# Scores of layer 1 as three products of split halves

## The chip, the cores and the metric

The kernel runs on all 8 cores of one Trainium2 chip. Every core runs the same program on its own half of the queries of one of four batches. A time is the device time, in microseconds, of the slowest core in one execution; lower is better.

## The reference, cut to what matters

Two layers follow each other, each an attention and a feed-forward part beside it: `x = x + attention(layernorm(x)) * silu(ffn(layernorm(x)))`. Layer 0's feed-forward part is a mixture of eight experts, layer 1's a network whose weights are looked up in a table of 16 values. The change touches layer 1's attention alone:

```
c_q  = rmsnorm(x @ w_q_down.T);  q = c_q @ w_q_up.T        # 16 heads, 128 plain + 64 rotated columns each
kv   = x @ w_kv_down.T;          c_kv, k_rope = kv[..., :64], kv[..., 64:]
k    = concat(rmsnorm(c_kv) @ w_k_up, rope(k_rope));       v = rmsnorm(c_kv) @ w_v_up
attn = softmax(causal(concat(q_nope, rope(q_rope)) @ k.T / sqrt(192)))
out  = (attn @ v) @ w_o.T
```

The 64 rotated key columns are the same for all heads. The output is compared in float32.

## The kernel before, in words

**Stages.** The kernel is a row of stages with a barrier between them: `at0`/`at0i` and `hd0` (layer 0's attention), `moe`, `be` (`between`), `hd1` (layer 1's attention, the function `heads` with `layer = 1`) and `fi` (`finish`). Up-projections are folded into the products around them, so that a query of layer 1 is 64 latent rows and 64 rotated rows for each head, and the keys are the same for all heads: `KE` (latent rows 0 to 63, rotated rows 64 to 127, for even heads) and `KO` (the two halves swapped, for odd heads). Both are written in `between` and are 128 rows by 512 columns of F32.

**Split products.** `matmul3` (L74 to L78) makes a product of two numbers that are each kept as two halves, `hi` and `lo` of type F32R, as three products: hi by hi, hi by lo, lo by hi. A `Split` names such a pair; `hi` is a copy to F32R by ScalarE, `lo` the difference, a subtraction on VectorE or POOL (GpSimd). The query products of layer 1 are made in this way already. Its scores are not: `scores` (L793 to L810) makes one F32 product of 128 queries with 256 keys (the first tile, `i = 0`) or 512 keys (`i = 1`), and a bf16 product that adds the causal mask.

**Heads and pairs.** The stage goes over 8 pairs of heads. In pair p each engine goes through its own list, written out by hand, and semaphores tie the lists together:

- TensorE: for the even head `scores(h, 0)`, the query products of pair p + 1 (`queries`: six products for the latent rows, six for the rotated rows), the values of pair p - 2, transposes of earlier probabilities, `scores(h, 1)`, transposes; for the odd head `scores(h, 0)`, transposes, `scores(h, 1)`, transposes. The first scores of a pair wait for `qn_copied` (latent rows written) and `rp_done` (rotated rows written), and for the bank that the exponential of the odd head's first tile has to free.
- ScalarE: for the even head `queries(p + 1)` (L870 to L874: two copies of 64x256 from PSUM into `QE` and `QO`), `exps(h, 0)`, copies of transposed tiles, `exps(h, 1)`; for the odd head `exps(h, 0)`, copies, `lut_high` (one copy of a finished lookup chunk), `exps(h, 1)`. The copy of the pair's last outputs stands in the even head.
- VectorE: for the even head `maxes(h, 0)`, the reciprocal of the head before, `turns(p + 1)` (the rotation: two products with sine and cosine, L935 and L936, and a shuffle, L938), `maxes(h, 1)` and the first level of a lookup selection (L307, 1152 columns); for the odd head `maxes(h, 0)`, the reciprocal, the scaling of outputs, the later levels of the selection, the bits of the next lookup chunk (L277 to L284), `maxes(h, 1)`.
- POOL: for each pair `turns(p + 1)` (L1013 to L1022: two sums of 64x256 that write the rotated rows of `QE` and `QO`), the low half of outputs (L1026), the low half of the lookup chunk (L326), and the eight leaves of the next chunk (L293). Lookup chunks belong to pairs 1 to 6.
- SP sends the inverse sums of each pair to memory and back.

## Time and profile before

| | us |
|---|---|
| median of 2 runs | 431.71 (430.41 to 433.01) |
| the profiled execution | 432.76 |
| its span on the slowest core (core 6) | 430.9 |
| spans of the 8 cores | 424.6 to 430.9 |
| TensorE busy | 346.8 (80%) |
| VectorE busy | 284.8 (66%) |
| ScalarE busy | 217.4 (50%) |
| POOL busy | 210.4 (49%) |

The stage `hd1` runs from about 318 to 403 us of the span. PE is TensorE, PEld its weight loads, DVE VectorE, ACT ScalarE. Busy shares are averages over stages with different limits, so a change in one stage is read from that stage. Instructions that depend on each other across engines show as idle time with a releaser, the instruction that ended it. TensorE's clock has two levels, 1.2 and 2.4 GHz; the profile gives the granted clock of a stretch as a share of the upper one.

### The profile page before, as it was taken

Reading aid. Unit: us, or ns where it says so; the run is one execution under the profiler, and the core shown is the slowest. Engines: PE = TensorE matmul, PEld = TensorE weight load, DVE = VectorE, ACT = ScalarE, POOL = GpSimd, SP = SyncE. Lnnn points to the kernel's source line nnn. Section 1 sums busy time; section 2 is a strip of 40 time slices with the busy share of each in tenths; the row PEclk is TensorE's granted clock in tenths of the full one; section 3 lists DMA queues with packets and bytes.
Section 4 is the critical chain, followed back from the end, with each engine's and each line's share of the span. In section 5 each row is a group of like instructions: output and inputs, shape, how many; then the busy total and the mean of one; then the engine's idle time right before and its main releaser. Section 6 shows DMA issues by size and latency. Waiting matters only on the chain. (4 is left out here: it accounts for less than half of the span.)

```text
span 430.9 us, 5948 instructions; the slowest of 8 cores (424.6 to 430.9 us)
## 1 busy us (share of the span) xinstructions
PE 346.8 (80%) x1772; PEld 248.4 (58%) x1772; DVE 284.8 (66%) x604; ACT 217.4 (50%) x551; POOL 210.4 (49%) x242
## 2 busy tenths in 40 slices
PE   4675886997978978799999796687758979786796
PEld 2563454655645645377777584466446656563595
DVE  2634777598887886303999998679653787887431
ACT  2550255466665666424745545357543664554530
POOL 1504403266868673242969691140202778796200
PEclk9866968899989989889999899969857996989899
DMA  6312100230332110041482705015200000100000
GB/s 161 113 52 84 38 24 4 83 86 3 100 89 97 39 41 19 21 172 30 147 264 51 250 16 174 0 62 173 75 1 0 12 28 27 29 26 14 12 2 24
DMA packets 17126, 28.47 MB, mean 66 GB/s; under 512 B 3172, under 2 KB 9664, under 8 KB 16968
## 3 DMA queue, kind: packets, MB, share of 16 engines
q1 hardware_dynamic: 15080, 26.04, 19.5%
q10 hardware_dynamic: 2016, 2.07, 1.6%
q8 instruction: 14, 0.23, 0.2%
q14 instruction: 16, 0.13, 0.1%
HBM read 27.78 MB, written 0.32 MB: 65 GB/s over the span
## 5 line engine op out<-in xcount | busy, mean ns | idle before, releaser
L293 POOL TENSOR_SCALAR all_lut_leaf<-all_lut_bit,all_lut_steps,all_lut_table 128x288 f32<-128x288 int32 x128 | 80.7, 645 | 28.9 <-DVE all_lut_bits L284 28.0
L879 ACT ACTIVATE hd_probs<-hd_s_ps,hd_negmax 128x128 f32<-128x128 f32 (+2 forms) x96 | 51.7, 543 | 63.8 <-DVE hd_negmax L943 63.1
L943 DVE TENSOR_REDUCE hd_negmax<-hd_s_ps 128x1 f32<-128x128 f32 (+2 forms) x96 | 45.3, 502 | 24.0 <-PE hd_s_ps L807 13.9
L307 DVE COPY_PREDICATED all_lut_leaf<-all_lut_bits,all_lut_leaf 128x1152 f32<-128x1152 uint8 (+2 forms) x48 | 53.6, 1118 | 8.1 <-POOL all_lut_leaf L293 7.5
L823 PE MATMUL hd_t_ps<-all_identity,hd_probs 128*128 128x128 f32 x256 | 41.9, 290 | 16.2 <-ACT hd_probsT L888 15.9
L1022 POOL TENSOR_TENSOR hd_QE<-all_gate,hd_RS 64x512 f32<-64x512 f32 (+1 forms) x16 | 18.1, 1131 | 72.6 <-DVE hd_RS L938 66.6
L823 PEld LDWEIGHTS hd_t_ps<-all_identity,hd_probs 128*128 128x128 f32 x256 | 30.2, 148 | 31.2 <-issue 21.9
L326 POOL TENSOR_TENSOR all_lut_weights_lo<-all_lut_leaf,all_lut_weights_hi 128x288 fp32r<-128x288 f32 x16 | 13.2, 825 | 52.0 <-ACT all_lut_weights_hi L318 52.0
L888 ACT ACTIVATE hd_probsT<-hd_t_ps 128x128 f32<-128x128 f32 (+1 forms) x64 | 25.4, 430 | 21.3 <-PE hd_t_ps L823 21.3
L805 PE MATMUL hd_s_ps<-at0i_KE,hd_QE 128*128 128x128 f32 (+3 forms) x64 | 28.8, 567 | 8.2 <-POOL at0i_KO L1022 5.0
L935 DVE TENSOR_TENSOR hd_RS<-hd_fold_ps,at0i_sin 128x512 f32<-128x512 f32 x16 | 11.0, 685 | 19.3 <-PE hd_fold_ps L78 19.3
L805 PE MATMUL hd_s_ps<-at_KE,hd_QE 128*128 128x256 f32 (+1 forms) x32 | 14.5, 538 | 11.1 <-POOL hd_QO L1022 8.6
L1251 DVE SCALAR_TENSOR_TENSOR moe_UL<-moe_up_ps,moe_b_up,moe_UH 128x512 fp32r<-128x512 f32 x16 | 11.2, 743 | 18.4 <-ACT moe_UH L1204 18.4
L831 PE MATMUL hd_o_ps<-hd_probsT,at0i_V 128*64 128x512 f32 (+3 forms) x128 | 21.0, 474 | 1.4 <-ACT hd_probsT L888 1.4
L805 PE MATMUL hd_s_ps<-at0i_KO,hd_QO 128*128 128x128 f32 (+3 forms) x64 | 21.9, 450 | 0.0
L805 PEld LDWEIGHTS hd_s_ps<-at0i_KE,hd_QE 128*128 128x128 f32 x64 | 13.5, 252 | 11.8 <-issue 10.5
L1022 POOL TENSOR_TENSOR hd_QO<-all_gate,hd_RS 64x512 f32<-64x512 f32 (+1 forms) x16 | 19.3, 1209 | 1.2
L1122 POOL TENSOR_TENSOR moe_lo_up<-at_moe_raw_up,moe_hi_up 128x512 fp32r<-128x512 f32 x8 | 11.2, 1395 | 17.4 <-ACT moe_hi_up L1198 17.4
L1217 ACT ACTIVATE moe_GH<-moe_G 128x512 fp32r<-128x512 f32 x16 | 9.7, 633 | 18.8 <-DVE moe_G L1275 18.7
L879 ACT ACTIVATION_READ_ACCUMULATOR hd_probs<-hd_s_ps,hd_negmax 128x1 f32 x96 | 18.9, 197 | 0.0
L1026 POOL TENSOR_TENSOR head_outputs<-head_outputs_unsplit,head_outputs 128x512 fp32r<-128x512 f32 (+1 forms) x14 | 14.9, 1061 | 8.0 <-ACT head_outputs L894 7.3
L76 PE MATMUL moe_down_ps<-moe_GH,moe_hi_down 128*128 128x512 f32 x32 | 13.8, 432 | 6.1 <-DVE moe_GL L1280 6.1
(307 smaller groups left out, 986.6 us busy)
## 6 DMA issues: line engine op xcount, KB each, us to landing
weights_to_fold<-in_fold SPq DMA_DIRECT2D x8, 640.0 KB, 4.2
at0i_stage_fold<-in_fold SPq DMA_DIRECT2D x8, 448.0 KB, 4.5
at_moe_raw_up<-in_w_up SPq DMA_DIRECT2D x8, 256.0 KB, 4.5
at_moe_raw_gate<-in_w_gate SPq DMA_DIRECT2D x8, 256.0 KB, 4.3
at_moe_raw_down<-in_w_down SPq DMA_DIRECT2D x8, 256.0 KB, 4.1
all_lut_index<-in_index ACTq DMA_DIRECT2D x14, 144.0 KB, 3.1
head_outputs_unsplit<-inv_sums SPq DMA_DIRECT2D x14, 128.0 KB, 3.2
at0i_stage_plain<-in_plain SPq DMA_DIRECT2D x8, 192.0 KB, 4.3
```

The source lines that it names most:

```text
L76: nc.tensor.matmul(out, w_hi, x_hi, start=first, stop=False)
L293: nc.gpsimd.tensor_scalar(g["leaf"][:, i, :], g["bit0"][:], g["steps"][:, i:i + 1], g["table"][:, 2 * i:2 * i + 1], ALU.mult, ALU.add).the ...
L307: nc.vector.copy_predicated(at[:, :, 0, :], mask, at[:, :, gap, :]).then_inc(lut.level_done, 1)
L326: nc.gpsimd.tensor_tensor(g["LL"][:, cols], g["leaf"][:, 0, :], plain(g["LH"][:, cols]), ALU.subtract).then_inc(lut.lo, 1)
L805: nc.tensor.matmul(out, q[:, p % 2, i * P:(i + 1) * P], kk[:, p % st.kbuf, 0:SEES[i] * P], start=True, stop=False)
L823: mm = nc.tensor.transpose(t_ps[i % 2][:, j * P:(j + 1) * P], PR[:, h % BACK, starts[i] + j, :], ident[:])
L831: mm = nc.tensor.matmul(o_ps[e * LAT:(e + 1) * LAT, FIRST[j] * P:NQ], st.V[:, j, :], PT[:, e, j, FIRST[j] * P:NQ], start=j == 0, stop=j == ...
L879: nc.scalar.activation(PR[:, h % BACK, starts[i]:starts[i + 1], :], score(h, i).rearrange("p (j n) -> p j n", j=SEES[i]), ACT.Exp, bias=NM ...
L888: nc.scalar.activation(PT[:, h % 2, 0:SEES[i], i * P:(i + 1) * P], t_ps[i % 2][:, 0:SEES[i] * P].rearrange("p (j n) -> p j n", j=SEES[i]), ...
L943: nc.vector.tensor_reduce(NM[:, h % BACK, i:i + 1], score(h, i), AX.X, ALU.max, negate=True).then_inc(s.max_done, 1)
L1022: nc.gpsimd.tensor_tensor(dst, RM[rows, r % 2, 0:cols], RS[rows, r % 2, 0:cols], ALU.add).then_inc(s.rp_done, 1)
L1026: nc.gpsimd.tensor_tensor(st.outs.lo[:, p, :], scaled(p), plain(st.outs.hi[:, p, :]), ALU.subtract).then_inc(s.o_lo, 1)
```

## The change

The scores of layer 1 become three F32R products each. `QE` and `QO` are kept as `hi` and `lo`, and so are the keys, in `KES` and `KOS`, which lie in memory that is free in this stage. The keys are split once at the start of the stage, by ScalarE (two copies of 128x512) and VectorE (two subtractions). The latent rows of the queries are copied to `hi` by ScalarE as before, and VectorE subtracts for `lo` (`queries_low`, two subtractions of 64x256, behind `turns` in its list and ahead of `maxes(h, 1)`). The rotated rows are summed by POOL in one instruction of 128x256 in place of two of 64x256; ScalarE copies both halves to `hi` (`turned_high`, behind `exps(h, 1)` of the even head), and POOL makes both `lo` in two subtractions. The first scores of a pair also wait for `qn_low`. POOL's former wait for earlier scores moves to ScalarE's `turned_high`.

```diff
...
+        "KEYS1": at("keys1_split", outs - FOLD_BUFS * FOLD1_WIDTH, F32R, FOLD_BUFS * FOLD1_WIDTH),
...
-        QE, QO = k.sb("QE", [P, 2, NQ]), k.sb("QO", [P, 2, NQ])
+        if layer == 0:
+            QE, QO = k.sb("QE", [P, 2, NQ]), k.sb("QO", [P, 2, NQ])
+        else:
+            split = lambda n: Split(*(k.sb(f"{n}{part}", [P, 2, NQ], F32R) for part in ("H", "L")))
+            QE, QO = split("QE"), split("QO")
+            KES, KOS = (Split(*(g["KEYS1"][:, (2 * i + j) * SEQ:(2 * i + j + 1) * SEQ] for j in range(2))) for i in range(2))
...
-        s = k.named("qn_ready qn_copied rp_ready rp_read rp_turned rp_done s_ready max_done exp_done inv_done norm_done "
+        s = k.named("qn_ready qn_copied qn_low keys_hi keys_lo rp_summed rp_high rp_ready rp_read rp_turned rp_done s_ready max_done exp_done inv_done norm_done "
...
                 wait(pe, s.qn_copied, p)
+                if layer == 1:
+                    wait(pe, s.qn_low, p)
...
                     pe.wait_ge(s.rp_done, 2 * NK * (p + 1))
+                    if layer == 1:
+                        pe.wait_ge(s.qn_low, p + 1)
+                        if p == 0:
+                            pe.wait_ge(s.keys_lo, 2)
...
-                q, kk = (QO, KO) if e else (QE, KE)
                 out = score(h, i)
-                nc.tensor.matmul(out, q[:, p % 2, i * P:(i + 1) * P], kk[:, p % st.kbuf, 0:SEES[i] * P], start=True, stop=False)
+                if layer == 0:
+                    q, kk = (QO, KO) if e else (QE, KE)
+                    nc.tensor.matmul(out, q[:, p % 2, i * P:(i + 1) * P], kk[:, p % st.kbuf, 0:SEES[i] * P], start=True, stop=False)
+                else:
+                    q, kk = (QO, KOS) if e else (QE, KES)
+                    matmul3(nc, out, q.hi[:, p % 2, i * P:(i + 1) * P], q.lo[:, p % 2, i * P:(i + 1) * P],
+                            kk.hi[:, 0:SEES[i] * P], kk.lo[:, 0:SEES[i] * P], True, False)
...
             def queries(p):
                 act.wait_ge(s.qn_ready, p + 1)
...
-                nc.scalar.activation(QE[0:LAT, p % 2, :], pj_ps[0][0:LAT, 0:NQ], ACT.Copy)
-                nc.scalar.activation(QO[LAT:P, p % 2, :], pj_ps[0][LAT:P, 0:NQ], ACT.Copy).then_inc(s.qn_copied, 1)
+                qe, qo = (QE, QO) if layer == 0 else (QE.hi, QO.hi)
+                nc.scalar.activation(qe[0:LAT, p % 2, :], pj_ps[0][0:LAT, 0:NQ], ACT.Copy)
+                nc.scalar.activation(qo[LAT:P, p % 2, :], pj_ps[0][LAT:P, 0:NQ], ACT.Copy).then_inc(s.qn_copied, 1)
+            def turned_high(p):
+                act.wait_ge(s.rp_summed, p + 1)
+                wait(act, s.s_ready, 2 * TILES * (p - 1))
+                for rows, q in ((slice(LAT, P), QE), (slice(0, LAT), QO)):
+                    nc.scalar.activation(q.hi[rows, p % 2, :], RM[rows, p % 2, 0:NQ], ACT.Copy).then_inc(s.rp_high, 1)
...
+            if layer == 1:
+                for whole, parts in ((KE, KES), (KO, KOS)):
+                    nc.scalar.activation(parts.hi, whole[:, 0, :], ACT.Copy).then_inc(s.keys_hi, 1)
             queries(0)
+            if layer == 1:
+                turned_high(0)
...
                 exps(h, TILES - 1)
+                if layer == 1 and e == 0 and p + 1 < PAIRS:
+                    turned_high(p + 1)
...
+            def queries_low(p):
+                dve.wait_ge(s.qn_copied, p + 1)
+                for rows, q in ((slice(0, LAT), QE), (slice(LAT, P), QO)):
+                    ins = nc.vector.tensor_tensor(q.lo[rows, p % 2, :], pj_ps[0][rows, 0:NQ], plain(q.hi[rows, p % 2, :]), ALU.subtract)
+                ins.then_inc(s.qn_low, 1)
...
+            if layer == 1:
+                for i, (whole, parts) in enumerate(((KE, KES), (KO, KOS))):
+                    dve.wait_ge(s.keys_hi, i + 1)
+                    nc.vector.tensor_tensor(parts.lo, whole[:, 0, :], plain(parts.hi), ALU.subtract).then_inc(s.keys_lo, 1)
             turns(0)
+            if layer == 1:
+                queries_low(0)
...
                     turns(p + 1)
+                    if layer == 1:
+                        queries_low(p + 1)
                 maxes(h, TILES - 1)
...
                     pool.wait_ge(s.rp_turned, r + 1)
...
                     wide_done(p - 2)
+                    if layer == 1:
+                        nc.gpsimd.tensor_tensor(RM[:, p % 2, 0:NQ], RM[:, p % 2, 0:NQ], RS[:, p % 2, 0:NQ], ALU.add).then_inc(s.rp_summed, 1)
+                        pool.wait_ge(s.rp_summed, p + 1)
+                        for i, (rows, q) in enumerate(((slice(LAT, P), QE), (slice(0, LAT), QO))):
+                            pool.wait_ge(s.rp_high, 2 * p + i + 1)
+                            nc.gpsimd.tensor_tensor(q.lo[rows, p % 2, :], RM[rows, p % 2, 0:NQ], plain(q.hi[rows, p % 2, :]),
+                                                    ALU.subtract).then_inc(s.rp_done, 1)
+                        continue
```

## Rows read from the trace of the kernel before

**Rows 1.** Windows: each engine's busy us (instructions), TensorE's granted clock, DMA share, GB/s.
```profile
336.00:345.00 9.00, 8.99 (x62) 6.14 (x60) 6.28 (x21) 5.92 (x18) 7.60 (x11) 1.00 0.06 15
...
354.00:363.00 9.00, 7.02 (x34) 5.43 (x35) 6.65 (x18) 4.28 (x14) 8.25 (x13) 0.62 0.12 32
```

**Rows 2.** Waits from 317 to 401 us: total us, times, longest us.
```profile
ACT hd_probs L879 <- DVE hd_negmax L943: 22.3, 14, 3.4
...
DVE hd_negmax L943 <- PE hd_s_ps L809: 9.7, 6, 3.2
PE hd_s_ps L805 <- POOL hd_QO L1022: 8.6, 3, 2.9
...
DVE all_lut_leaf L307 <- POOL all_lut_leaf L293: 5.2, 3, 2.5
```

**Rows 3.** Timeline, first scores of pairs 0, 1, 2, 4 and 6: start, us, what.
```profile
324.39 1.19 PE L805 MATMUL hd_s_ps<-at_KE,hd_QE 128*128 128x256 f32 x2 [2.89 <-POOL hd_QO L1022]
...
331.41 0.67 PE L805 MATMUL hd_s_ps<-at_KE,hd_QE 128*128 128x256 f32 x2 [0.66 <-ACT hd_probs L879]
...
337.36 0.60 PE L805 MATMUL hd_s_ps<-at_KE,hd_QE 128*128 128x256 f32 x2
...
355.98 1.19 PE L805 MATMUL hd_s_ps<-at_KE,hd_QE 128*128 128x256 f32 x2 [2.86 <-POOL hd_QO L1022]
...
377.96 0.67 PE L805 MATMUL hd_s_ps<-at_KE,hd_QE 128*128 128x256 f32 x2 [2.82 <-POOL hd_QO L1022]
```

**Rows 4.** Timeline, score products and query products of TensorE.
```profile
329.62 1.02 PE L805 MATMUL hd_s_ps<-at_KO,hd_QO 128*128 128x512 f32 x2
...
330.48 0.27 PE L809 MATMUL hd_s_ps<-all_own_mask_bf,all_identity_bf 128*128 128x256 bf16 x1
...
332.15 0.28 PE L77 MATMUL hd_pj_ps<-at_latent_q_lo,at_w_latent_hi 128*128 128x256 f32 x1
...
332.27 0.28 PE L78 MATMUL hd_pj_ps<-at_latent_q_hi,at_w_latent_lo 128*128 128x256 f32 x1
...
337.79 0.27 PE L809 MATMUL hd_s_ps<-all_own_mask_bf,all_identity_bf 128*128 128x256 bf16 x1
...
357.61 0.41 PE L78 MATMUL hd_pj_ps<-at_latent_q_hi,at_w_latent_lo 128*128 128x256 f32 x1
357.82 0.41 PE L76 MATMUL hd_pj_ps<-at_latent_q_hi,at_w_latent_hi 128*128 128x256 f32 x1
```

**Rows 5.** Timeline, POOL's first sum of the stage.
```profile
322.73 0.72 POOL L1022 TENSOR_TENSOR hd_QE<-all_gate,hd_RS 64x256 f32<-64x256 f32 x1 [17.47 <-DVE hd_RS L938]
```

**Rows 6.** Timeline, ScalarE's first copy, then rotation, maxima and exponentials of pair 0.
```profile
320.25 0.38 ACT L873 ACTIVATE hd_QE<-hd_pj_ps 64x256 f32<-64x256 f32 x1 [3.16 <-PE hd_pj_ps L78]
...
328.31 0.42 DVE L935 TENSOR_TENSOR hd_RS<-hd_pj_ps,loaded_ahead 128x256 f32<-128x256 f32 x1 [2.05 <-PE hd_pj_ps L78]
...
329.32 1.01 DVE L943 TENSOR_REDUCE hd_negmax<-hd_s_ps 128x1 f32<-128x512 f32 x2
...
330.04 0.69 ACT L879 ACTIVATE hd_probs<-hd_s_ps,hd_negmax 128x512 f32<-128x512 f32 x1 [1.57 <-DVE hd_negmax L943]
...
330.71 0.46 ACT L879 ACTIVATE hd_probs<-hd_s_ps,hd_negmax 128x256 f32<-128x256 f32 x1
```

**Rows 7.** Timeline, selections, sums and leaves in pairs with lookup chunks.
```profile
352.49 1.44 DVE L307 COPY_PREDICATED all_lut_leaf<-all_lut_bits,all_lut_leaf 128x1152 f32<-128x1152 uint8 x1 [1.36 <-POOL all_lut_leaf L293]
...
352.72 1.77 POOL L1022 TENSOR_TENSOR hd_QE<-all_gate,hd_RS 64x256 f32<-64x256 f32 x1 [0.26 <-PE hd_s_ps L809]
...
354.56 1.32 POOL L1022 TENSOR_TENSOR hd_QO<-all_gate,hd_RS 64x256 f32<-64x256 f32 x1
...
357.94 4.55 POOL L293 TENSOR_SCALAR all_lut_leaf<-all_lut_bit,all_lut_steps,all_lut_table 128x288 f32<-128x288 int32 x8 [0.34 <-DVE all_lut_bits L284]
...
364.49 1.90 DVE L307 COPY_PREDICATED all_lut_leaf<-all_lut_bits,all_lut_leaf 128x1152 f32<-128x1152 uint8 x1
...
385.16 1.61 DVE L307 COPY_PREDICATED all_lut_leaf<-all_lut_bits,all_lut_leaf 128x1152 f32<-128x1152 uint8 x1
```

## The prediction, made blind

> **What bounds the kernel now.** I read the busy tenths first, and they settle nothing: TensorE is busy in 80% of the span, and of layer 1's attention stage (318 to 403 us of 430.9) the windows show the same mixture everywhere. [Rows 1] give two such windows: at full clock TensorE works all nine microseconds and POOL 7.6 of them, in the other the granted clock is 0.62 and POOL is at 8.25. No engine is the bound of the stage; a ring of waits is. So I went on to the waits of the stage [rows 2]: the exponentials of ScalarE wait for VectorE's maxima (22.3 us), TensorE's scores wait three times, 8.6 us together, for POOL to have written the last half of the queries, and VectorE's lookup selection waits for POOL's leaves. Then to the timeline, for the starts of a pair's first scores [rows 3]. Pairs 0 and 1 take 7.02 and 5.95 us; here POOL has no lookup work yet, and the pair is one pass of scores, next queries, rotation, sums. From pair 2 on POOL makes the eight leaves of a lookup chunk in each pair, and in the later pairs two kinds of period alternate. In the first kind TensorE stands still for about 2.8 us until POOL's second sum is done (355.98, 377.96); in the second VectorE is late, because the scores it needs come from a TensorE that was held up.
>
> **Products.** A score product in F32 goes as two records. For 256 columns they take 0.43 us until the next product starts (337.36 to 337.79), for 512 columns 0.86 (329.62 to 330.48) [rows 3, 4]. An F32R product of 256 columns takes 0.12 at full clock and 0.21 at the lower level [rows 4]. Three of them are 0.36 instead of 0.43; for 512 columns, taken as twice that, 0.71 instead of 0.86. A pair has two scores of each width, so TensorE saves 0.44 us a pair at full clock and about twice that at the lower one: 3.5 to 7 us in eight pairs. But that is TensorE's time, and only the two score groups that stand ahead of a pair's rotation and of its second maximum lie on the ring: 0.2 each at the lower clock, 0.1 each at the full one.
>
> **Keys.** Two 128x512 copies on ScalarE and two subtractions on VectorE as the stage opens. The same ScalarE works for 0.38 us on its first copy at 320.25 after waiting 3.16 us [rows 6], and VectorE's first work in the stage, the rotation, comes behind the same products. Two copies of 512 columns, under 0.69 each (the bound is the exponential of that size [rows 6]), fit into that wait. I cost the keys at nothing; without that cover they would be 1.4 us, once.
>
> **Opening, pair 0.** The first of POOL's two sums of 64 rows starts at 322.73 and takes 0.72 [rows 5]; the scores start at 324.39, 1.66 later. Now there is one sum of 128 rows, taken at the same 0.72 (every engine works on all rows at once; the bound for double the rows is 1.44), then ScalarE's copy of 0.38, then two subtractions of 0.72 with 0.07 between them (354.49 to 354.56 [rows 7]). For each hand-over I take 0.10, as from POOL's last sum to the scores (355.88 to 355.98 [rows 3, 7]). That is 2.91: **+1.3.**
>
> **Pairs 0 and 1.** ScalarE's list puts `turned_high(p+1)` behind `exps(h, 1)` of the even head. That needs the maximum of the same scores, which VectorE makes behind the rotation of the next pair, and now also behind `queries_low`. So the first scores of the next pair hang on this chain, in the order in which it runs: from the scores' start to the rotation 3.92 (324.39 to 328.31 [rows 3, 6]), less 0.21 for the cheaper scores; rotation 1.01 (to 329.32); `queries_low`, two instructions at a third of that, 0.68; maximum, until the exponential starts, 0.72 (to 330.04); that exponential, until the next instruction, 0.67 (to 330.71); one high copy 0.38 [rows 6]; two subtractions and the hand-overs, 1.71 as above. Sum 8.9, at the lower clock in which these rows stand. Pair 0 took 7.02: **+1.9**. For pair 1 I have to choose the clock, because its old row is at the full one. TensorE's last product of pair 0 ended 6.4 after the pair's start (330.75 [rows 4]), now some 0.7 earlier, and the next can start at 8.9: 3.2 us without work; after 2.89 us of waiting it started at the lower clock at 324.39, and likewise after 2.86 at 355.98 [rows 3]. So I take the lower one: 8.9 against 5.95, **+2.9**. At the full clock the twelve products of the queries and four of the scores are 0.09 cheaper each, 1.5 in all: +1.4 is the other end. POOL's first leaves stand behind the sums of pair 2 and move with them, so all later pairs start 6.1 us late.
>
> What else waits behind the new instructions: on ScalarE, `turned_high` holds the exponential of the odd head's first tile (0.7 us per pair, inside the chain above, as it ends before the second subtraction); on VectorE `queries_low` holds the second maximum, which from pair 2 on costs nothing, since VectorE waits there for those scores anyway (9.7 us in six waits over the stage [rows 2]). POOL's DMA queue carries nothing; SP's transfers of the inverses keep their place.
>
> **Pairs with lookups.** In the first kind of period VectorE's first-level selection starts as the leaves end (352.49), POOL's sums run beside it, stretched to 1.77 and 1.32 from 0.72, and end 3.39 after that start; the next leaves start 5.45 after it (357.94) [rows 7]. Now the sum ends as the old first one did, at 2.0; ScalarE and two hand-overs bring 2.6; two subtractions are 1.5 at the least (0.72 each) and 2.7 at the most (1.32 each). I take 1.9, nearer the lower end, as VectorE goes on alone while ScalarE copies: 4.5, **1.1 later** than before, bounds 0.7 and 1.9. From that start to the next first-level selection it took 8.51 (355.98 to 364.49) at the lower clock and 7.20 (377.96 to 385.16) where most of it was at the full one. The first of these gives 0.4 back for two cheaper score groups, so the period of two costs **+0.7**. The second I put at 8.1 as well, because the wait before it is now 3.9 and not 2.82: 1.1 + 0.9, **+2.0**. In the second kind of period VectorE's selection starts late, the sum is done by then and the subtractions fit where the exponential was the last to end: 0. The pair with the first chunk I also put at 0, as its leaves and its scores are late by the same 6.1. Behind the last pair nothing is added; its scores give **-0.3**.
>
> Here a rule speaks against the change. The rows show a 64x256 sum of 0.72 stretched to 1.77 beside a selection of 1.44 [rows 5, 7]. The Trainium skill (SBUF — State Buffer, "SBUF: two separate sides") says that VectorE and GpSimd share a pair of ports as an exclusive lock, held for a whole instruction, while the other blocks. The stretched sums agree. By it each subtraction may meet one whole selection, and the sum above would take the upper bound; that is the fourth rival.
>
> **Sum.** 1.3 + 1.9 + 2.9 + 0.7 + 2.0 - 0.3 = 8.5 us. The profiled execution took 432.76 (span 430.9 and 1.9 around it), 1.05 over the median of 431.71. Against the median: 431.7 + 8.5 = **440.2**, which is 2.0% slower. About 2% is what a measurement of this kernel can tell from no change, so this forecast stands right on the border; its own range, by the 0.7 to 1.9 of the subtractions and half a microsecond in each chain, is 438.7 to 441.9.
>
> **Rivals.** (1) The clock stays up: pair 1 and the second lookup period run at full clock. For it: at 377.96 TensorE still started fast after 2.82 us. Against: 324.39 and 355.98 did not. 1.5 + 1.2 less, 437.5. Chance 0.18. (2) The clock falls in more pairs, as every pair of the new ring leaves TensorE 2 us or more without work: two more pairs that the leaves do not cover, at 1.5 each, 443.2. Chance 0.18. (3) Not slower: the split rides inside time that POOL and ScalarE have. It decides at the second subtraction: if that ends before the exponential of the odd head has freed the scores' bank, which is what the start at 331.41 waited for [rows 3], the ring keeps its length and TensorE's saving counts. Then +1.3 at the opening and -3.5: 429.5. For it: in five of the eight pairs the scores do not wait for POOL [rows 2]. Against: the copy stands behind the very exponential that before only had to precede the odd head's. Chance 0.10, and 0.03 of it for a saving, at the lower clock throughout, that passes 2%. (4) Each subtraction is blocked for a whole selection: 0.8 more (1.9 for 1.1) in the two periods above and 0.8 in the pair with the first chunk, 442.6. Chance 0.07. That three products save nothing gets no chance: the query products of this same stage show the price. The forecast keeps 0.47, half of it on either side of the border.
>
> Slower by over 2%: 0.24 + 0.18 + 0.07 = 0.49. Within 2%: 0.23 + 0.18 + 0.07 = 0.48. Faster: 0.03. The range leaves out rival 3 and the far ends of 2 and 4: 435.5 to 445.5.
>
> **What would show it.** In the new profile: first scores at about 325.7, 334.6 and 343.5, each waiting for POOL's second subtraction; a lower granted clock behind the second of them; ScalarE's high copies right behind the exponential of the even head; periods near 11 us from pair 3 on; a last leaf group about 9 us later. Wrong would be: pairs 0 and 1 under 8 us; TensorE's scores waiting for ScalarE or VectorE instead; the last pairs with no further loss; or a selection on VectorE that grew as much as POOL's work did.

## The result

The changed kernel takes 442.82 us (median; 440.17 to 447.34), the kernel before, run beside it, 431.56 (429.61 to 433.01). The ratio is 1.026, with a 95% interval of 1.023 to 1.029: slower by more than 2%. The profiled execution took 443.56, with a span of 441.8 on its slowest core, 434.0 to 441.8 over the eight.

The time is that of the slowest core, and the cores enter this stage at different moments (313.4 to 318.6 us before, 312.1 to 320.3 after). So I read the stage itself on each core: from the first query product of layer 1's attention to the first product of the last stage. It is 89.4 us before and 98.9 after (medians of the eight cores), **9.4 us more**. The median core enters it at 316.1 before and 316.2 after, and 22.9 us follow it in both: nothing changed outside. The two medians lie 11.3 us apart, 1.8 more. Which core happens to be late does not explain that: the slowest core is 2.7 to 2.8 us above the median core for either kernel, in the mean over their executions. More likely the 89.4, which comes from one execution, is high. Its median core took 428.5 us; in 40 of 42 other executions of the kernel before, beside the first and the last experiments, it took 424.8 to 428.6, 426.6 in the mean. So a stage that is up to 2 us under 89.4 is not by itself a gain, and the ratio of whole times has to confirm it.

The stage in pieces, medians of the eight cores: the opening up to pair 0's first scores, the periods from one pair's first scores to the next pair's, and the last pair with what follows it.

| us | opening | 0 | 1 | 2 | 3 | 4 | 5 | 6 | last | stage |
|---|---|---|---|---|---|---|---|---|---|---|
| before | 5.79 | 7.01 | 5.95 | 8.05 | 10.57 | 11.46 | 10.53 | 9.86 | 20.21 | 89.4 |
| after | 6.00 | 9.41 | 9.31 | 10.66 | 10.93 | 10.80 | 10.79 | 10.79 | 20.13 | 98.9 |
| difference | +0.21 | +2.40 | +3.36 | +2.61 | +0.36 | -0.66 | +0.26 | +0.93 | -0.08 | +9.4 |

Pairs 0, 1 and 2 hold 8.4 of the 9.4. In one profile below (turned_high ahead in three pairs) one die ran at a lower clock than the other; its figures are those of the other die.

### The profile page after: what moved, and what is told of

It reads as the page before. It is cut to its first block and busy times, and to the rows that moved or that the text cites. A ratio compares the mean times of both kernels' runs of the same rounds, so it can differ in the third digit from the quotient of the medians.

```text
span 441.8 us, 6073 instructions; the slowest of 8 cores (434.0 to 441.8 us)
## 1 busy us (share of the span) xinstructions
PE 343.5 (78%) x1804; PEld 251.2 (57%) x1804; DVE 296.3 (67%) x622; ACT 225.1 (51%) x569; POOL 214.2 (48%) x250
## 5 line engine op out<-in xcount | busy, mean ns | idle before, releaser
L308 DVE COPY_PREDICATED all_lut_leaf<-all_lut_bits,all_lut_leaf 128x1152 f32<-128x1152 uint8 (+2 forms) x48 | 55.6, 1158 | 7.4 <-POOL all_lut_leaf L294 6.7
L1077 POOL TENSOR_TENSOR hd_QE<-all_gate,hd_RS 64x512 f32<-64x512 f32 x8 | 10.2, 1275 | 43.7 <-DVE hd_RS L970 43.0
L76 PE MATMUL hd_s_ps<-keys_split,hd_QEH 128*128 128x256 f32 (+1 forms) x16 | 7.3, 455 | 20.7 <-POOL hd_QOL L1071 20.7
L1067 POOL TENSOR_TENSOR all_gate<-all_gate,hd_RS 128x256 f32<-128x256 f32 x8 | 5.8, 729 | 28.0 <-DVE hd_RS L970 27.2
L319 ACT ACTIVATE all_lut_weights_hi<-all_lut_leaf 128x288 fp32r<-128x288 f32 x16 | 7.1, 441 | 22.6 <-DVE all_lut_leaf L308 21.0
```

Of the source, the lines that this page charges most:

```text
L76: nc.tensor.matmul(out, w_hi, x_hi, start=first, stop=False)
L308: nc.vector.copy_predicated(at[:, :, 0, :], mask, at[:, :, gap, :]).then_inc(lut.level_done, 1)
```

## The profile after

The waits of the stage, from 317 to 415 us (total us, times, longest us). They answer to [rows 2].

```profile
PE hd_s_ps L76 <- POOL hd_QOL L1071: 20.7, 8, 4.3
ACT hd_probs L904 <- DVE hd_negmax L982: 20.3, 14, 2.6
POOL hd_QEL L1071 <- ACT hd_QEH L899: 12.1, 8, 3.2
DVE hd_negmax L982 <- PE hd_s_ps L826: 9.5, 6, 3.5
```

TensorE's first scores waited for POOL three times, 8.6 us in all; now they do so in all eight pairs, 20.7 us. POOL in turn waits for ScalarE's high copies in all eight. The timeline of pair 0 shows the chain (start, us, engine, line, what; in brackets the idle time ahead of it and what ended it):

```profile
330.42 0.41 DVE L976 TENSOR_TENSOR hd_QEL<-hd_pj_ps,hd_QEH 64x256 fp32r<-64x256 f32 x1
330.61 0.73 POOL L1067 TENSOR_TENSOR all_gate<-all_gate,hd_RS 128x256 f32<-128x256 f32 x1 [5.12 <-DVE hd_RS L970]
330.85 0.43 DVE L976 TENSOR_TENSOR hd_QOL<-hd_pj_ps,hd_QOH 64x256 fp32r<-64x256 f32 x1
331.30 1.02 DVE L982 TENSOR_REDUCE hd_negmax<-hd_s_ps 128x1 f32<-128x512 f32 x2
332.03 0.69 ACT L904 ACTIVATE hd_probs<-hd_s_ps,hd_negmax 128x512 f32<-128x512 f32 x1 [2.54 <-DVE hd_negmax L982]
...
332.83 0.41 ACT L899 ACTIVATE hd_QEH<-all_gate 64x256 fp32r<-64x256 f32 x1
...
333.38 0.72 POOL L1071 TENSOR_TENSOR hd_QEL<-all_gate,hd_QEH 64x256 fp32r<-64x256 f32 x1 [2.05 <-ACT hd_QEH L899]
...
334.18 0.72 POOL L1071 TENSOR_TENSOR hd_QOL<-all_gate,hd_QOH 64x256 fp32r<-64x256 f32 x1
...
335.00 0.41 PE L76 MATMUL hd_s_ps<-keys_split,hd_QEH 128*128 128x256 f32 x1 [2.36 <-POOL hd_QOL L1071]
```

POOL's sum is done at 331.34. ScalarE could copy it then, but its list has the exponential first; that waits for the maximum, which stands behind the two subtractions of L976. So ScalarE copies at 332.83, and the scores start 3.66 us after the sum's end. The later pairs start at 344.27, 354.96 and so on (first scores, answering to [rows 3]):

```profile
344.27 0.36 PE L76 MATMUL hd_s_ps<-keys_split,hd_QEH 128*128 128x256 f32 x1 [2.05 <-POOL hd_QOL L1071]
...
354.96 0.36 PE L76 MATMUL hd_s_ps<-keys_split,hd_QEH 128*128 128x256 f32 x1 [1.85 <-POOL hd_QOL L1071]
...
387.47 0.36 PE L76 MATMUL hd_s_ps<-keys_split,hd_QEH 128*128 128x256 f32 x1 [3.03 <-POOL hd_QOL L1071]
```

The windows (busy us and instructions of PE, PEld, DVE, ACT and POOL, then the granted clock, DMA share, GB/s) show TensorE below its upper clock in pairs 1 and 2, where the kernel before had pair 2 at 1.00 [rows 1], and VectorE busy for 10.34 of 11 us in a late pair:

```profile
336.00:345.00 9.00, 6.95 (x44) 5.99 (x43) 6.06 (x18) 5.39 (x16) 2.90 (x5) 0.86 0.00 0
345.00:355.00 10.00, 8.15 (x54) 6.09 (x53) 6.72 (x15) 5.85 (x17) 6.37 (x10) 0.83 0.06 15
...
388.00:399.00 11.00, 7.86 (x61) 5.89 (x62) 10.34 (x23) 6.75 (x20) 9.64 (x14) 1.00 0.10 27
```

In a steady pair (timeline from 383 us) POOL's instructions and VectorE's selections lie across each other:

```profile
383.39 0.74 POOL L1067 TENSOR_TENSOR all_gate<-all_gate,hd_RS 128x256 f32<-128x256 f32 x1 [0.17 <-POOL all_lut_leaf L294]
383.45 1.97 DVE L308 COPY_PREDICATED all_lut_leaf<-all_lut_bits,all_lut_leaf 128x1152 f32<-128x1152 uint8 x1
...
384.81 1.16 POOL L1071 TENSOR_TENSOR hd_QEL<-all_gate,hd_QEH 64x256 fp32r<-64x256 f32 x1 [0.68 <-ACT hd_QEH L899]
...
386.04 1.67 DVE L308 COPY_PREDICATED all_lut_leaf<-all_lut_bits,all_lut_leaf 128x576 f32<-128x576 uint8 x2
386.05 1.32 POOL L1071 TENSOR_TENSOR hd_QOL<-all_gate,hd_QOH 64x256 fp32r<-64x256 f32 x1
```

The two subtractions, 0.72 in pair 0, take 1.16 and 1.32 here.

## The experiments

The theory is that the serial chain of splits makes the loss; its rivals are TensorE's lower clock, and contention of POOL and VectorE. The table has medians of the eight cores as above, each from one profiled execution, and the whole time as a ratio to the kernel before on the same chip with its 95% interval.

| run | opening | 0 | 1 | 2 | 3 | 4 | 5 | 6 | last | stage | ratio |
|---|---|---|---|---|---|---|---|---|---|---|---|
| rotated rows unsplit | 5.13 | 7.70 | 6.18 | 8.18 | 10.57 | 10.09 | 10.58 | 9.92 | 20.48 | 88.9 | 1.002 (1.000 to 1.004) |
| latent rows unsplit | 6.78 | 9.01 | 8.47 | 9.14 | 11.43 | 11.22 | 10.82 | 10.97 | 20.35 | 98.4 | 1.027 (1.023 to 1.031) |
| queries_low behind maxes | 5.98 | 9.03 | 8.82 | 9.21 | 11.87 | 11.01 | 11.24 | 12.17 | 19.41 | 99.2 | 1.024 (1.019 to 1.029) |
| turned_high ahead, 2 pairs | 6.00 | 7.95 | 6.46 | 9.38 | 11.04 | 11.41 | 10.82 | 10.80 | 19.57 | 93.8 | 1.016 (1.009 to 1.023) |
| turned_high ahead, 3 pairs | 6.04 | 7.95 | 6.47 | 8.77 | 11.87 | 11.10 | 10.82 | 10.81 | 19.88 | 93.7 | 1.021 (1.016 to 1.026) |
| TensorE filled | 6.29 | 9.89 | 8.18 | 9.18 | 11.17 | 10.80 | 10.72 | 10.86 | 20.23 | 97.9 | 1.030 (1.023 to 1.037) |
| 3 pairs, low halves deferred | 5.97 | 7.96 | 6.47 | 8.76 | 11.87 | 11.43 | 10.68 | 10.78 | 19.68 | 94.2 | 1.017 (1.010 to 1.024) |
| the same, latent rows unsplit | 6.77 | 7.95 | 6.46 | 8.78 | 11.87 | 10.67 | 10.70 | 10.83 | 20.27 | 94.5 | 1.017 (1.014 to 1.021) |
| queries unsplit | 5.43 | 6.87 | 5.53 | 8.17 | 10.56 | 9.89 | 10.89 | 10.09 | 19.81 | 87.3 | 1.000 (0.998 to 1.002) |
| before, deferred | 5.36 | 6.86 | 5.96 | 8.05 | 10.57 | 10.46 | 10.25 | 9.93 | 19.35 | 86.6 | 0.993 (0.988 to 0.998) |
| before, deferred, again | 5.76 | 6.92 | 5.95 | 8.05 | 10.57 | 9.84 | 10.57 | 9.83 | 19.62 | 86.7 | 0.998 (0.995 to 1.000) |
| rotated unsplit, deferred | 5.44 | 7.71 | 6.19 | 8.17 | 10.57 | 9.91 | 9.94 | 9.93 | 18.99 | 87.2 | 1.000 (0.998 to 1.002) |

**Rotated rows unsplit.** POOL's sums write the high halves; `turned_high` and POOL's subtractions go. VectorE writes the zeros of the low rows once, as the stage opens.

```diff
-                        nc.gpsimd.tensor_tensor(RM[:, p % 2, 0:NQ], RM[:, p % 2, 0:NQ], RS[:, p % 2, 0:NQ], ALU.add)...
...
+                        for rows, q in ((slice(LAT, P), QE), (slice(0, LAT), QO)):
+                            nc.gpsimd.tensor_tensor(q.hi[rows, p % 2, :], RM[rows, p % 2, 0:NQ], RS[rows, p % 2, 0:NQ], ALU.add)...
```

> This kernel is the changed one, but the rotated rows of the queries are not split: POOL's two sums write the high halves directly, as in the kernel before, ScalarE makes no turned_high, and the low rows are zeros (the product of the rotated rows' low half is so left out; TensorE's work is the same). Measure: the stage from the first query product to the first product of the last stage, 89.4 us before and 98.9 after (median of the 8 cores). Theory A, the serial chain (rotation, queries_low, maxes, exponential, turned_high, two subtractions, next pair): with its tail gone, only queries_low's 0.84 us a pair stay, so the stage falls to 91 to 93 and the whole to about 436. Theory B, TensorE's lower clock from the shorter products: TensorE's work is unchanged, so the stage stays over 97. Theory C, POOL and VectorE hold each other up: one POOL instruction of three fewer a pair, 0.72 us, so 8 x 0.72 = 5.8 at most in steady pairs, and less in the first ones: 94 to 96.

88.9 us: below the range that the chain gave, and in whole time level with the kernel before (1.002). Without the split of the rotated rows the whole loss is gone: with the keys' split, `queries_low` and all the products still in place, pairs 0 and 1 are only 0.69 and 0.23 above the kernel before. Pairs 1 and 2 ran at a granted 1.00 here, so this run does not part the chain from the clock that falls with it. The openings compare at equal clock only. At the lower level this run's is 5.74 (core 3), the kernel before's 5.79: the keys cost nothing there. At the upper level it is longer, 5.12 against 4.56 in the kernel before with deferred low halves (below), whose opening is the same. Most of that is the two zeroings, 0.48 each on VectorE: in the changed kernel, which has none, the rotation starts 1.86 us after the first query product at that level, against 1.70, so the keys cost 0.16 there.

**Latent rows unsplit.** `queries_low` goes, and VectorE writes the zeros in its place once.

```diff
...
+                    nc.vector.memset(plain((QE, QO)[i].lo[((slice(0, LAT), slice(LAT, P))[i]), :, :]), 0.0).then_inc(s.keys_lo, 1)
...
-                    if layer == 1:
-                        queries_low(p + 1)
...
```

> The changed kernel without queries_low: the low rows of the latent queries are zeros, set once (the product of the latent rows' low half is left out; TensorE's work is the same). Stage 89.4 us before, 98.9 after. Theory A, the chain: two subtractions of 0.42 us leave the chain of the first three pairs, 2.5 us; in the steady pairs they leave VectorE, which is busy for 10.3 of 10.8 us there, up to 0.84 each: 93 to 96. Theory B, the lower clock: over 98. Theory C, contention of VectorE and POOL: more than 0.84 a pair, as the neighbours get shorter too: under 92.

98.4 us. A and C missed; B's number came out, though pairs 0 to 2 did gain 0.40, 0.84 and 1.52 (pair 2's is the clock: 9.14 at a granted 1.00, see the run with TensorE filled). Part was given back in the opening (+0.78). That is the price of this run's zeros and not of the change: behind them the rotation starts 2.63 us after the first query product in place of 1.86, at the upper clock. Without it the stage would be about 97.6 (an estimate, 98.4 less 0.8), and B's number would not have come out either. The lookup pairs gave back 1.1 more (pairs 3 to 6). VectorE, busy for 10.1 of 10.8 us in pairs 5 and 6 of the changed kernel, is not by itself what makes the loss there. The timeline of a late pair shows what took the place:

```profile
392.36 1.46 DVE L308 COPY_PREDICATED all_lut_leaf<-all_lut_bits,all_lut_leaf 128x1152 f32<-128x1152 uint8 x1 [0.71 <-POOL all_lut_leaf L294]
392.50 1.86 POOL L1060 TENSOR_TENSOR all_gate<-all_gate,hd_RS 128x256 f32<-128x256 f32 x1 [0.17 <-POOL all_lut_leaf L294]
```

VectorE, early now, waits 0.71 for the leaves, and its selection starts 0.14 ahead of POOL's sum. That sum takes 1.86 in place of 0.74.

**queries_low behind maxes.**

```diff
                     turns(p + 1)
-                    if layer == 1:
-                        queries_low(p + 1)
                 maxes(h, TILES - 1)
+                if layer == 1 and e == 0 and p + 1 < PAIRS:
+                    queries_low(p + 1)
```

> The changed kernel with queries_low behind maxes(h, 1) of the even head in place of ahead of it. Nothing is left out. Stage 89.4 us before, 98.9 after. Theory A, the chain: maxes, the exponential and turned_high come 0.84 us earlier in each pair, and queries_low is done before POOL's second subtraction, so 0.84 from each of the first three pairs, and from the steady pairs nothing, as VectorE's work is the same: 96.4 (95.5 to 97). Theory B, the lower clock: 98.9. Theory C, contention: queries_low now runs beside POOL's subtractions and each stretches the other: 98 or more.

99.2 us. Pairs 0 to 2 gained 0.38, 0.49 and 1.45 (pair 2's again at a granted 1.00), but pairs 3 to 6 lost 3.0. That is theory C's number without its reason, as the early pairs, where `queries_low` lies beside POOL's subtractions, did gain. In a late pair POOL's sum again starts behind a selection that waited for the leaves, and takes 1.85.

**turned_high ahead of the exponential, in pairs 0 and 1.**

```diff
+                if layer == 1 and e == 0 and p < 2:
+                    turned_high(p + 1)
                 exps(h, TILES - 1)
-                if layer == 1 and e == 0 and p + 1 < PAIRS:
+                if layer == 1 and e == 0 and 2 <= p and p + 1 < PAIRS:
                     turned_high(p + 1)
```

> The changed kernel with turned_high ahead of exps(h, 1) in pairs 0 and 1 (for the queries of pairs 1 and 2), and as before in the later pairs. Nothing is left out. Stage 89.4 us before, 98.9 after. Theory A, the chain: the maximum and the exponential (0.69 and 0.69 us and the handovers) leave the way to POOL's subtractions, so 1.5 to 2 us from each of the two pairs, less what the exponential's delay of 0.84 us costs behind it: 95 to 97. Theory B, the lower clock: 98.9, and the stretches at a lower clock remain. Theory C, contention: the same work at the same places on POOL and VectorE, 98 or more.

93.8 us, 5.0 less, from the place of two copies in ScalarE's list; the whole time's ratio falls from 1.026 to 1.016. Pair 0 goes from 9.41 to 7.95 and pair 1 from 9.31 to 6.46. Pair 1's share includes the clock, which came back with the shorter wait (1.00 for 0.82). In the timeline ScalarE now copies right behind POOL's sum (329.61 + 0.73), and 2.2 us later the scores start, in place of 3.66:

```profile
329.61 0.73 POOL L1069 TENSOR_TENSOR all_gate<-all_gate,hd_RS 128x256 f32<-128x256 f32 x1 [5.12 <-DVE hd_RS L972]
...
330.37 0.41 ACT L899 ACTIVATE hd_QEH<-all_gate 64x256 fp32r<-64x256 f32 x1 [1.89 <-POOL all_gate L1069]
...
331.73 0.72 POOL L1073 TENSOR_TENSOR hd_QOL<-all_gate,hd_QOH 64x256 fp32r<-64x256 f32 x1
...
332.55 0.35 PE L76 MATMUL hd_s_ps<-keys_split,hd_QEH 128*128 128x256 f32 x1 [0.94 <-POOL hd_QOL L1073]
```

**The same in three pairs.** `p < 3` for `p < 2`.

> The changed kernel with turned_high ahead of exps(h, 1) in pairs 0, 1 and 2, one pair more than in the run that had it in two. Nothing is left out. Stage from the first query product to the last stage's first product (median of 8 cores): 89.4 us before, 98.9 changed, 93.8 with two pairs; the period of pair 2, from its first scores to the next pair's: 8.05, 10.66 and 9.38. Theory A, the chain of splits is what stretches pair 2 too: its period falls to 8.3 to 8.8 and the stage to 92.8. Theory B, TensorE's lower clock stretches pair 2: period 9.4 and stage 93.8 as with two pairs. Theory C, POOL's list (the sum, two subtractions and the leaves of chunk 0) is already the limit in pair 2: what pair 2 gains is given back in pair 3, stage 93.8.

Pair 2 falls to 8.77, as the chain says, and the stage stays (93.7), as theory C says: pair 3 rises to 11.87. The split of pair 4's queries stands in POOL's list behind pair 3's leaves. These start when the lookup allows: on core 7 31.9 us after the stage's start, with two pairs 31.6, though pair 3's first scores start 0.6 earlier. In whole time the gain over the changed kernel is not clear here (1.021, 1.016 to 1.026).

**TensorE filled.**

```diff
+                if layer == 1 and i == 0 and e == 0 and p > 0:
+                    wait(pe, s.exp_done, TILES * (h - 1) + 1)
+                    for _ in range(10):
+                        nc.tensor.matmul(score(h, 0), QH[:, 0, 0:P], QH[:, 0, :], start=True, stop=True)
```

> The changed kernel with ten F32R products of 256 columns put ahead of the first scores of pairs 1 to 7, into the bank of these scores, which overwrite them; they run while TensorE waits for POOL's subtractions (1.9 to 3.0 us), and take 1.2 us at full clock and 2.1 at the lower. Nothing is left out. Stage 98.9 us in the changed kernel, with a granted clock of 0.83 to 0.86 in pairs 1 to 5. Theory B, the lower clock makes a good part of the loss (pair 2's 10.66 above all): with TensorE filled the clock is over 0.95 in those pairs, pairs 1 to 3 fall by 0.5 or more each and the stage is 96.5 or less. Theories A and P, the chain and POOL's list: the stage is 98.4 to 99.4 whatever the clock does.

97.9 us, between the two expectations. The clock did rise in pairs 1 and 2 (windows of that run, core 1):

```profile
339.00:347.00 8.00, 6.72 (x48) 5.69 (x48) 5.64 (x18) 5.16 (x15) 2.32 (x4) 0.95 0.01 2
347.00:357.00 10.00, 9.31 (x77) 7.70 (x75) 7.64 (x19) 6.30 (x18) 7.01 (x11) 1.00 0.04 13
```

Pair 2 fell from 10.66 to 9.18. The changed kernel itself shows the same on two cores: there pair 2 ran at a granted 1.00 and took 9.14 and 9.15, on the six others (0.84 on core 6) it took 10.65 to 10.69. So the clock is 1.5 of pair 2's 2.61. It does not all come back: on those two cores pair 1 ran lower instead (0.70 and 9.9 us, in place of 0.82 and 9.3), which leaves 1.0 over both pairs. In pair 1 the clock is up to 1.1 (8.18 at a granted 1.00 in this run, 9.31 at 0.82). Over the whole stage the edit gains 1.0, since the opening and pairs 0 and 3 gave some back. So seventy more products do not make the stage longer; the whole time is not shorter either (1.030, 1.023 to 1.037).

**Low halves deferred.** POOL makes the low halves of the outputs of pairs 0 to 4 in pair 7; in the changed kernel with turned_high ahead in three pairs, and in the kernel before.

```diff
-                if p >= 3:
+                if layer == 0 and p >= 3:
                     out_low(p - 3)
...
-            out_low(PAIRS - 3)
-            out_low(PAIRS - 2)
+            for p in range(0 if layer == 1 else PAIRS - 3, PAIRS - 1):
+                out_low(p)
```

> As the run with turned_high ahead in three pairs, and POOL makes the low halves of the outputs of pairs 0 to 4 (0.84 us each, in pairs 3 to 7 of its list so far) behind its last lookup work, in pair 7. Nothing is left out. Theory P, POOL's list is a full ring in pairs 3 to 6 (its period there 10.79 us: the leaves 4.55, the sum 0.74, a handover 0.68, two subtractions 1.16 and 1.32, two low halves 0.84 and 0.85, and handovers): each of the four periods falls by 0.84 to 0.94, so the stage falls by 3.4 to 3.8, to about 89.2. Theory V, VectorE, busy for 10.3 of 10.8 us, is the ring: the periods keep over 10.5, the stage falls by less than 1.2. Theory B, the lower clock: no gain.

> The kernel before (F32 scores, no split of keys or queries) with the low halves of the outputs of pairs 0 to 4 moved behind POOL's last lookup work in the same way. Nothing is left out. Periods of pairs 3 to 6 of the kernel before: 10.57, 11.46, 10.53, 9.86. Theory P, POOL's list sets the lookup pairs there as well (every second one waits 2.8 to 2.9 us for POOL's sum): two to four of the periods fall by 0.84 to 0.94, so 86 to 87.7 us for the stage against 89.4, and about 429 in all. Theory V, VectorE or the scores themselves set them: 89 to 89.4 and 431.6.

The changed kernel gained nothing (94.2), so POOL's list alone is not its limit either. The kernel before's stage is 2.8 us shorter (86.6), of which the whole time shows a part (see below).

**Both lists lighter.** The deferred kernel without `queries_low`.

> Turned_high ahead in three pairs and POOL's low halves of outputs deferred, as in the run before that gained nothing by it, and also without queries_low (the product of the latent rows' low half is left out; TensorE's work is the same). Taking 0.84 us a pair from VectorE alone moved the stage from 98.9 to 98.4, taking it from POOL alone from 94.2 to 94.2. Theory J, the two lists are two rings of about 10.7 us that are tied to each other (VectorE's bits release POOL's leaves, these release VectorE's first selection): only both lighter give a shorter period, so pairs 3 to 6 fall from 11.87, 11.43, 10.68 and 10.78 to 10.1 or so each, and the stage from 94.2 to 90.5 to 92. Theory H, the handovers between ScalarE, POOL and TensorE set the period and no list does: 93.5 or more.

94.5 us, 0.8 of it the zeros in the opening, and pairs 3 to 6 at 11.87, 10.67, 10.70 and 10.83: theory J falls, and H was right in its number. What does set the period can be followed in two timelines. First the kernel before with deferred low halves, on core 0:

```profile
365.03 4.54 POOL L293 TENSOR_SCALAR all_lut_leaf<-all_lut_bit,all_lut_steps,all_lut_table 128x288 f32<-128x288 int32 x8 [0.20 <-DVE all_lut_bits L284]
...
369.61 1.44 DVE L307 COPY_PREDICATED all_lut_leaf<-all_lut_bits,all_lut_leaf 128x1152 f32<-128x1152 uint8 x1 [1.38 <-POOL all_lut_leaf L293]
...
371.66 1.68 DVE L307 COPY_PREDICATED all_lut_leaf<-all_lut_bits,all_lut_leaf 128x576 f32<-128x576 uint8 x2
...
373.37 0.44 ACT L318 ACTIVATE all_lut_weights_hi<-all_lut_leaf 128x288 fp32r<-128x288 f32 x1 [0.53 <-DVE all_lut_leaf L307]
...
373.96 0.80 POOL L326 TENSOR_TENSOR all_lut_weights_lo<-all_lut_leaf,all_lut_weights_hi 128x288 fp32r<-128x288 f32 x1 [0.96 <-ACT all_lut_weights_hi L318]
```

The next leaves start at 374.96. This is a ring of the lookup alone: leaves on POOL, selections on VectorE, the high half on ScalarE, the low half on POOL, then the next leaves, 9.93 us from 365.03. The deferred kernel with unsplit rotated rows settles on 9.9 in pairs 4 to 6. Now the run with both lists lighter:

```profile
373.12 4.55 POOL L294 TENSOR_SCALAR all_lut_leaf<-all_lut_bit,all_lut_steps,all_lut_table 128x288 f32<-128x288 int32 x8 [0.20 <-DVE all_lut_bits L285]
...
377.57 0.69 DVE L980 TENSOR_REDUCE hd_negmax<-hd_s_ps 128x1 f32<-128x512 f32 x1 [1.73 <-PE hd_s_ps L822]
...
378.18 1.73 DVE L308 COPY_PREDICATED all_lut_leaf<-all_lut_bits,all_lut_leaf 128x1152 f32<-128x1152 uint8 x1
...
382.82 0.81 POOL L327 TENSOR_TENSOR all_lut_weights_lo<-all_lut_leaf,all_lut_weights_hi 128x288 fp32r<-128x288 f32 x1 [0.96 <-ACT all_lut_weights_hi L319]
```

The leaves end at 377.67, but the maximum ahead of the selection is itself late, because it waited 1.73 us for scores: the selection starts 0.51 after the leaves' end in place of 0.04. It then shares its time with POOL's sum and takes 1.73 in place of 1.44. 9.93 + 0.47 + 0.29 = 10.69, and the next leaves start at 383.83, 10.71 later. The scores are late for two reasons. One is the split, which holds a pair's first scores back: in a steady pair of the kernel before they start 3.52 us after the leaves' end (352.46, 0.26 ahead of the sum, to 355.98 [rows 3, 7]); in the changed kernel it is 4.25 (383.22, 0.17 ahead of the sum, to 387.47), here 4.28 (377.67 to 381.95). The other is the clock. From this pair's first scores, at 371.25, to those that the maximum needs TensorE took 5.22 us at a granted 0.67, in the next pair 3.73 at 1.00 (windows of that run):

```profile
371.25:376.47 5.22, 5.22 (x35) 4.36 (x35) 3.90 (x14) 2.74 (x8) 4.15 (x7) 0.67 0.19 53
381.95:385.68 3.73, 3.73 (x35) 3.09 (x35) 3.18 (x12) 1.80 (x5) 2.66 (x5) 1.00 0.24 79
```

In that next pair the selection starts as the leaves end, takes 1.45, and the next leaves come 10.34 later (383.83 to 394.17). The ring of 9.93 was one at a granted 1.00; the one ahead of it in the same timeline, at 0.71, took 10.41 (354.62 to 365.03). So at equal clock the split costs 0.3 to 0.4 in a steady pair, as far as these pairs show, and the lower clock about as much.

**Queries unsplit.** Both edits of the first two runs: no half of the queries is split.

> The changed kernel without any split of the queries: ScalarE's copies and POOL's sums write the high halves, the low halves are zeros (both products' low halves of the queries are left out; three products a score and the keys' split stay). It shows what the change is worth if the split cost nothing. Stage: 89.4 us before, 98.9 changed, 88.9 with the rotated rows alone unsplit. Theory A and J: TensorE's saving is mostly beside the limiting lists; what comes off is queries_low in pairs 0 and 1 (0.84 each at most) and a little in the opening: 87 to 88.5. Rival: TensorE's time is on the path, and its saving of 3.5 to 7 us shows once the splits are gone: 82.5 to 86.

87.3 us, as theories A and J have it. Against the one profile of the kernel before that is 2.1 us of the stage, but the whole time is level (1.000, 0.998 to 1.002): with no split of the queries to pay for, a gain from the three products is not shown.

**Which version is best.**

> The run with the rotated rows unsplit (their low half's product left out; stage 88.9 us), with POOL's low halves of the outputs of pairs 0 to 4 moved into pair 7. Moving them took the kernel before from 89.4 to 86.6 (85.0 to 88.6 by core). If the split products bring nothing beside POOL's list, this one ends beside it, 86 to 87. If VectorE's two subtractions for the latent rows (0.84 us a pair) make VectorE's list the limit, as in the changed kernel, 88 to 89. If the shorter products count, 84 to 85.5.

> The kernel before with the low halves of the outputs of pairs 0 to 4 deferred, a second time, with more rounds. Theory P (POOL's list is a limit of the lookup pairs in the kernel before): ratio to the kernel before 0.990 to 0.995, the stage 85 to 88.6 by core. Rival: the first ratio (0.9928) was the chip's own scatter: 0.998 to 1.002.

The first reached 87.2, some of it its zeros in the opening (5.12 against 4.56 at the upper clock), and not below the kernel before with deferred low halves (86.7). Its pairs 3 to 6 settle on the same 9.9. So the shorter products give nothing beside the lookup's ring. That second kernel's stage is 2.7 to 2.8 us shorter in both runs, but by core it runs from 84.9 to 88.7, the 89.4 that it is held against is high, and the whole time is 0.993 in the first, 0.998 (0.995 to 1.000) in the second. It is at best a little faster than the kernel before, and ahead of the changed one by more than 2%.

## Why the prediction came out as it did

The prediction gave 440.2 us in a range of 435.5 to 445.5; the time was 442.82. Its terms:

- **Opening, +1.3: right at equal clock.** The medians differ by 0.21 only, because the opening came at another clock. In the changed kernel core 6 had its opening near the upper level and core 2 at the lower one (windows):

```profile
319.60:325.60 6.00, 1.68 (x13) 1.52 (x13) 3.05 (x8) 2.62 (x6) 2.16 (x3) 0.94 0.00 0
...
316.20:323.30 7.10, 2.90 (x12) 2.66 (x13) 3.13 (x8) 2.73 (x6) 2.16 (x3) 0.50 0.00 0
```

  In the kernel before, core 6 and six others had it at the lower level, 5.8 us:

```profile
318.60:324.40 5.80, 2.91 (x13) 2.65 (x13) 1.12 (x4) 0.76 (x2) 1.44 (x2) 0.50 0.00 0
```

  7.1 against 5.8 is +1.3; at the upper level it is 6.0 against 4.6 (core 0 of the kernel before with deferred low halves, whose opening is the same). I had not thought that the opening has two clocks.
- **Pairs 0 and 1, +1.9 and +2.9: right, a little small.** +2.40 and +3.36. The first scores came at 325.59, 335.00 and 344.27, where 325.7, 334.6 and 343.5 were forecast, each behind POOL's second subtraction. That the first of them came so close is luck: on this core the stage began 1.0 later than in the profile before (319.6 for 318.6), and the opening was 0.2 longer, not 1.3. The two subtractions of `queries_low` took 0.84 and not 0.68: they start 0.43 apart (330.42 and 330.85), where a third of the rotation, 0.34, was taken. The copies' place behind the exponential, named as the chain's link, was shown by moving them: 1.46 and 2.85 of the 5.76 came back, the clock's part in pair 1 with them.
- **The pair with the first chunk, 0: this step failed.** It measured +2.61, the largest miss. I argued that leaves and scores are late by the same 6.1 us. They are, but the pair has its own two losses: the clock, 1.5 (9.15 at the upper level, 10.67 at 0.84, in the same kernel), and the chain, up to 0.6 of the rest (9.38 to 8.77 when the copies moved). Rival 2 had the mechanism, at 1.5 for each pair that the leaves do not cover, though only one such pair came; that its 443.2 lies nearer to the measured time than 440.2 is luck.
- **Pairs with lookups, +0.7 and +2.0: oversized.** Pairs 3 to 6 measured +0.36, -0.66, +0.26 and +0.93, +0.9 together. The delay behind the leaves is 0.73 (4.25 for 3.52) and not 1.1, by two misses against each other: POOL's sum, forecast to end 2.0 after the selection's start, ended 0.68 after it, as it started first; and the two subtractions, put at 1.9, took 2.56 (384.81 to 387.37), near the upper bound of 2.7. In place of two alternating kinds of period there is now one, near 10.8 in every pair. In pairs 3 and 4, at a granted 0.84, scores are late as above. In pairs 5 and 6, at 1.00, they are not; there VectorE's list is a full ring (10.1 busy and one wait of 0.5 in 10.8), and the maximum ahead of the selection starts as soon as `queries_low` is done:

```profile
382.27 0.43 DVE L976 TENSOR_TENSOR hd_QOL<-hd_pj_ps,hd_QOH 64x256 fp32r<-64x256 f32 x1
382.73 0.69 DVE L982 TENSOR_REDUCE hd_negmax<-hd_s_ps 128x1 f32<-128x512 f32 x1
```

  POOL's list (9.4 busy) is nearly as long. That several rings of like length lie beside each other would explain why taking 0.84 us from one list, from the other, or from both moved nothing.
- **queries_low from pair 2 on, 0, hidden by VectorE's wait for scores:** in pairs 5 and 6 that wait was gone and VectorE's list was full. The cover I named was not there, but taking the two subtractions away gained nothing there either.
- **Last pair, -0.3:** -0.08. **Keys, 0:** right at the lower clock, 0.16 at the upper.
- **TensorE's saving of 3.5 to 7 us, mostly off the ring:** the run without split queries is level with the kernel before in whole time, so about 1 us of it at most comes through (its interval ends at 0.998; its zeros in the opening are included).
- **Rival 4.** The row of VectorE's selection and POOL's sum in the second run fits the rule of the Trainium skill (SBUF — State Buffer, "SBUF: two separate sides") that one holder keeps the shared ports for a whole instruction: with the selection ahead by 0.14, the sum took 1.86 in place of 0.74. Its price did show in the two subtractions (2.56 for 1.9); in the time it did not, because the sum went ahead of the selection and the steady periods stayed below the forecast's.
- The last group of leaves came 9.57 later (390.66 to 400.23), where about 9 were forecast; 1.0 of it is the stage's later start on this core.
- **Signs of being wrong:** two of those I named came in part. Pairs 3 to 6 lost only 0.9 more together, and the selection grew (1.44 to 1.97) as much as POOL's subtractions did (0.72 to 1.16 and 1.32).

So that the sum came near is partly luck, as the errors of single terms nearly cancelled: 1.1 too much in the opening (by its clock) and 1.8 in the lookups, 3.6 too little in pairs 0 to 2 and 0.2 in the last, for 8.5 forecast and 9.4 measured in the stage. The other 1.7 that the forecast fell short by most likely come of the high profile of the kernel before, as said above. What stays open is the last 0.5 of pair 2, why the opening's clock differs, and which of the long lists stretches each single pair from 3 to 6, and by how much the clock does.

## What to carry to other kernels

Where an operand is split across three engines, the place of each new instruction in its engine's list matters more than its length: two copies of 0.4 us, put behind an exponential, cost 4.3 us in two pairs, the clock that fell with the wait included. Look for rings that run through several engines' lists; where several are nearly as long, taking work from one list gave nothing here. And before a product is made cheaper, find out whether TensorE's time is on the path at all: seventy added products did not lengthen this stage.

## What the runs showed of the hardware

Which of the two engines starts first decides who pays, and VectorE can be the one. In the changed kernel POOL's sum started 0.06 us ahead of the selection and kept its 0.74; the selection took 1.97 in place of 1.44. With the selection 0.14 ahead it took 1.46, and the sum 1.86. I had assumed that only POOL's work stretches, though the kernel before shows the other order too: its selection at 364.49 took 1.90 [rows 7], with POOL's low half of outputs (0.73) started 0.14 ahead of it. And one kernel, in one execution, ran the same pair at 1.00 on two cores and at about 0.84 on others, 1.5 us apart.
